# Chunk 0 of the first experts in two column groups, around the fifth tile's turning and the router

## The diff under test

The first 500 columns of chunk 0 (four tiles) are multiplied in front of the fifth tile's turning, when four tiles are in `xT`. Four tiles of the router stand behind that turning, the router's fifth tile behind the wait for the last eviction, and then chunk 0's remaining columns, as groups of 12 and 113 (the bank's border is at 512). The turning of the biases and chunk 1 follow. The products and their sums are the same.

```diff
-            turn_tile("turn3", 3, T - 1, 1 + (T - 1) % 2, (T - 1) // 2)
-
-            def logits(stage, weights, n, turns_done, q=0):
-                pe.wait_ge(xT_ready, XT_TURNED[turns_done])
-                take(stage, q, 0)
-                for t in range(T):
+            def logits(tiles):
+                for t in tiles:
                     for k in range(K):
-                        mm = pe.matmul(slot(q)[0:P, 16 * t:16 * t + n], xT[:, k, t * P:(t + 1) * P], weights[:, k, :],
+                        mm = pe.matmul(slot(3)[0:P, 16 * t:16 * t + NE + 1], xT[:, k, t * P:(t + 1) * P], gate_sb[:, k, :],
                                        start=(k == 0), stop=(k == K - 1))
-                mm.then_inc(full[q], 1)
+                return mm
 
-            def inner(dst_ps, weights, c, rows=128):
+            def inner(dst_ps, weights, c, columns=((0, BANK), (BANK, N - BANK))):
                 for k in range(K):
-                    for o, n in ((0, BANK), (BANK, N - BANK)):
+                    for o, n in columns:
...
+            FIRST_COLUMNS = (T - 1) * P
+            pe.wait_ge(ld_f1[0], 32)
+            pe.wait_ge(xT_ready, XT_TURNED[3] - 1)
+            take("inner1", 0, 0)
+            inner(slot(0), fw1[0], 0, [(0, FIRST_COLUMNS)])
+            turn_tile("turn3", 3, T - 1, 1 + (T - 1) % 2, (T - 1) // 2)
+            pe.wait_ge(ld_gate, 64)
+            take("route1", 3, 0)
+            logits(range(T - 1))
             pe.wait_ge(xT_ready, XT_TURNED[3])
-            inner_chunk(0)
+            logits([T - 1]).then_inc(full[3], 1)
+            inner(slot(0), fw1[0], 0, [(FIRST_COLUMNS, BANK - FIRST_COLUMNS), (BANK, N - BANK)]).then_inc(full[0], 1)
             pe.wait_ge(ld_small, 80)
             take("route1", 2, 0)
             pe.transpose(slot(2)[:, 0:FK], b1r[:, :], ident[0:FK, 0:FK]).then_inc(full[2], 1)
-            pe.wait_ge(ld_gate, 64)
-            logits("route1", gate_sb, NE + 1, 3, 3)
             inner_chunk(1)
```

More of the change, by code:

```diff
@@ L2498, in _ @@
                 turn_tile("turn3", 3, i - 1, 1 + (i - 1) % 2, (i - 1) // 2)
-            turn_tile("turn3", 3, T - 1, 1 + (T - 1) % 2, (T - 1) // 2)
-            def logits(stage, weights, n, turns_done, q=0):
-                pe.wait_ge(xT_ready, XT_TURNED[turns_done])
-                take(stage, q, 0)
-                for t in range(T):
+            def logits(tiles):
+                for t in tiles:
                     for k in range(K):
-                        mm = pe.matmul(slot(q)[0:P, 16 * t:16 * t + n], xT[:, k, t * P:(t + 1) * P], weights[:, k, :],
+                        mm = pe.matmul(slot(3)[0:P, 16 * t:16 * t + NE + 1], xT[:, k, t * P:(t + 1) * P], gate_sb[:, k, :],
                                        start=(k == 0), stop=(k == K - 1))
-                mm.then_inc(full[q], 1)
-            def inner(dst_ps, weights, c, rows=128):
+                return mm
+            def inner(dst_ps, weights, c, columns=((0, BANK), (BANK, N - BANK))):
                 for k in range(K):
-                    for o, n in ((0, BANK), (BANK, N - BANK)):
-                        mm = pe.matmul(dst_ps[0:rows, o:o + n], weights[:, k, c * rows:(c + 1) * rows],
-                                       xT[:, k, o:o + n], start=(k == 0), stop=(k == K - 1))
+                    for o, n in columns:
+                        mm = pe.matmul(dst_ps[:, o:o + n], weights[:, k, c * 128:(c + 1) * 128],
+                                       xT[:, k, o:o + n], start=(k == 0), stop=(k == K - 1), skip_group_check=True)
                 return mm
```

## What the kernel has to compute

```python
v = jnp.clip(x @ v_w + v_b, -V_MAX, V_MAX)
...
logits = x @ gate_w + gate_b
probs = jax.nn.softmax(logits, axis=-1)
topv, topi = jax.lax.top_k(probs, K)
...
h = jax.nn.gelu(jnp.einsum('bnd,edf->bnef', x, w1) + b1)
y = jnp.einsum('bnef,efd->bned', h, w2) + b2
ffn_out = jnp.einsum('bne,bned->bnd', comb, y)
```

## The kernel as it stood

| | before |
|---|---|
| median of 3 runs, us | 1474.32 (1473.06 to 1476.48) |
| the profiled execution's own time, us | 1484.3 |
| its span in the trace, us | 1482.5 |
| mean granted TensorE clock | 0.941 |
| busy, share of the span | PE 91%, VectorE 63%, ScalarE 37%, GpSimd 43% |
| chain that ended last, by engine | PE 73%, VectorE 15%, DMA 4%, ScalarE 3% |
| chunks of the inner products, line 2513, share of that chain | 6% |

### One profiled run, no edit

How to read it: one execution, slowest core, us unless ns; L and a number is a source line. 1 busy time by engine, 2 the same in 40 slices (tenths; PEclk the granted TensorE clock), 3 DMA queues, 4 the chain that set the end, 5 groups by cost and what they waited for, 6 DMA issues and landing times.

```text
span 1482.5 us, 22337 instructions
## 1 busy us (share of the span) xinstructions
PE 1344.4 (91%) x7387; PEld 1087.9 (73%) x7387; DVE 937.2 (63%) x2135; ACT 542.4 (37%) x636; POOL 644.4 (43%) x569
## 2 busy tenths in 40 slices
PE   7988688968999997999999999999989889989991
PEld 5765588545655557999999999999867669556660
DVE  8966898776247445565656656566158874467663
ACT  1011565231110024455554555545147651223330
POOL 7026777776666604433433433333167830121102
PEclk9999798979899997999999999999999989989995
DMA  7960000020270215878778777787579762346625
GB/s 182 70 129 6 2 2 2 2 65 2 52 241 9 66 53 214 298 250 301 268 272 290 269 283 261 281 284 250 147 259 331 250 199 64 117 129 202 197 102 180
DMA packets 112659, 243.84 MB, mean 164 GB/s; under 512 B 30397, under 2 KB 52090, under 8 KB 112492
## 3 DMA queue, kind: packets, MB, share of 16 engines
q1 hardware_dynamic: 77628, 136.46, 31.0%
q0 software_dynamic: 22432, 72.27, 17.3%
q10 hardware_dynamic: 12528, 34.22, 5.9%
HBM read 202.05 MB, written 45.31 MB: 167 GB/s over the span
## 4 chain that ended last, share of the span: by engine, by line
PE 73%; DVE 15%; DMA 4%; ACT 3%; issue 2%; POOL 1%; ACTq 1%; DVEq 0%; POOLq 0%; SPq 0%
PE PS L2595 25%; PE PS L2513 6%; PE PS L2552 5%; PE PS L2798 4%; PE PS L2809 4%; PE PS L2305 4%; PE PS L2654 3%; PE PS L2724 3%; PE PS L2585 3%; PE PS L2482 2%; PE PS L2454 2%; PE PS L2766 2%; DVE e L1281 2%; DVE e L1523 2%; DVE e L1560 1%
## 5 line engine op out<-in xcount | busy, mean ns | idle before, releaser
L814 POOL DMA_INDIRECT xg<-xn_dram,xrow x70 | 116.1, 1658 | 322.9 <-DVEq L1490 271.2
L2595 PE MATMUL PS<-whi,xhi 128*128 128x384 f32 x840 | 221.2, 344 | 1.0 <-ACTq L1072 1.0
L2595 PE MATMUL PS<-whi,xlo 128*128 128x384 f32 x840 | 214.4, 336 | 0.0
L2595 PE MATMUL PS<-wlo,xhi 128*128 128x384 f32 x840 | 213.0, 334 | 0.0
L1281 DVE TENSOR_TENSOR wlo<-raw,whi 128x2304 fp32r<-128x2304 f32 x68 | 175.3, 2578 | 39.0 <-ACTq L1055 33.9
L1053 ACT ACTIVATE whi<-raw 128x2304 fp32r<-128x2304 f32 x68 | 145.0, 2132 | 19.8 <-DMA raw<-in_L_gnn_W_rel 10.9
L2595 PEld LDWEIGHTS PS<-wlo,xhi 128*128 128x128 f32 x840 | 152.2, 188 | 0.0
L2595 PEld LDWEIGHTS PS<-whi,xlo 128*128 128x128 f32 x840 | 151.6, 188 | 0.0
L2595 PEld LDWEIGHTS PS<-whi,xhi 128*128 128x128 f32 x840 | 148.2, 189 | 1.3 <-issue 1.3
L1281 DVE TENSOR_TENSOR xlo<-PS,xhi 128x768 fp32r<-128x768 f32 x70 | 67.1, 958 | 123.5 <-ACTq L1064 118.7
L784 POOL DMA_INDIRECT zidxb<-zrow_dram,idxb x80 | 110.6, 1382 | 29.9 <-issue 29.9
(11 more groups left out here) (437 smaller groups left out, 2511.3 us busy)
## 6 DMA issues: line engine op xcount, KB each, us to landing
raw<-in_L_gnn_W_rel SPq DMA_DIRECT2D x68, 1152.0 KB, 7.8
z_dram<-xn ACTq DMA_DIRECT2D x70, 384.0 KB, 5.8
wroot<-in_L_ffn_w SPq DMA_DIRECT2D x12, 576.0 KB, 5.4
y_dram<-yb ACTq DMA_DIRECT2D x17, 384.0 KB, 3.8
pre<-in_L_ffn_w SPq DMA_DIRECT2D x9, 576.0 KB, 5.1
gw<-in_L_gnn_W SPq DMA_DIRECT2D x2, 2304.0 KB, 27.1
fw<-in_L_ffn_w SPq DMA_DIRECT2D x8, 576.0 KB, 6.3
fw<-in_L_ffn_w SPq DMA_DIRECT2D x1, 4608.0 KB, 18.6
```

The lines of the kernel that those rows point to most:

```text
L814: pool.indirect_dma_start(xg[b][j][:, :], None, xn_dram, bass.IndirectOffsetOnAxis(ap=xrow[:, b, j:j + 1], axis=0)).then_inc(x_gathered[b] ...
L2595: mm = pe.matmul(slot(q)[:, s * BANK:s * BANK + HALF], a[:, k, :], wt[:, k, s * HALF:(s + 1) * HALF], start=(k == 0 and part == 0), stop=( ...
```

## On the chip

Faster: a run takes 0.54% less time than it did.

| | before | after |
|---|---|---|
| median of 6 runs each, us | 1475.21 (1473.06 to 1478.05) | 1468.77 (1464.95 to 1474.48) |
| ratio after to before | | 0.9946, 95% interval 0.9921 to 0.9971 |
| the profiled execution, us (span) | 1484.3 (1482.5) | 1474.5 (1472.6) |
| instructions in the span | 22337 | 22361 |

The change makes the kernel faster by about half a per cent: 6.4 us between the medians, 8.0 us (4.3 to 11.7) by the ratio. The two traces are 9.9 us apart; 0.9 us of that lies ahead of the change.

The account below looks back on a forecast made before the run. TensorE was taken to carry the chain of waits: columns until 368.3 us, turning 369.0, router 376.9, short matmuls 381.3, so chunk 1 starts 4.5 us earlier. Predicted 1469.8 us, range 1467.2 to 1473.0.

Parts of the forecast that it names:

- a gain of 4.5 us: TensorE at chunk 1: starts near 381.5 us instead of 386.04, 4.5 us earlier.
- The first 500 columns run at full clock: First hole, before the fifth tile's turning: twelve matmuls of 500 columns at full clock, about 5.2 us, 363.1 to 368.3.
- The turning falls from 1.50 us to some 0.75: Fifth tile's turning on TensorE: about 1.3 us later, but halved from 1.50 to some 0.75 us, until 369.0.
- The router's 60 matmuls keep their 7.91 us: Router behind the turning: four tiles cover the eviction; its 60 matmuls keep 7.91 us, until 376.9.
- The 24 short matmuls of chunk 0's rest: Chunk 0's remaining 125 columns: 24 short matmuls, bound by weight loads, 0.18 us each at half clock, 4.4 us, until 381.3.
- Chunk 1 stays at half clock with 8.66 us, and the combine weights bring no new wait: Chunk 1 on TensorE: still half clock, 8.66 us; combine weights come about as it ends, so no new wait.
- The gain reaches the end: From chunk 1 into the outer products TensorE stays busy, so the 4.5 us gain should reach the end.
- The strongest way to the other side: Before the first columns: clock falls, they take 10.4 us, chunk 1 starts near 386.7, giving 1475 us; no separate chance given.

Follow-up runs that it names:

- both kernels with half a chunk more: Half a chunk of extra matmuls in front of chunk 2, written over by it: in the changed kernel ratio 0.9967, in the kernel before 0.9988.

## Review

### Why the total was right and its parts were not

The measured gain has two causes. Filling TensorE's two idle holes ahead of chunk 0 is worth 3.0 us: from the fifth head product to chunk 2 it took 41.55 us before and 38.59 after. Within the noise this passes to the end one for one: five kernels that took from 2.9 us less to 3.2 us more up to the outer products end from 8.0 to 1.8 us below the kernel before, in step. The larger part, about 5 us, has nothing to do with the order of the work: the change makes TensorE's program 24 instructions longer ahead of a branch 700 us later, and a wait of 3.4 us just behind that branch, in the message stage of the relational network, disappears (the gap below; in all likelihood a wait for code). With 24 idle instructions put into the kernel before, and nothing else, the gap disappeared as well and the kernel became 4.7 us faster (ratio 0.9968, interval 0.9947 to 0.9989).

Forecast were 1469.8 us and a gain of 4.5 us; 1468.8 us and 6.4 us by the medians came out. Two steps failed. The forecast took the local gain for the whole effect, where some 5 us came from the place of later code. And the local gain itself was too large by 1.5 us: the router and the short matmuls behind it, put at 7.91 and 4.4 us, took 8.31 and 5.29. The two misses go opposite ways, so that the total came within about 1 us of the forecast is luck; with the local gain alone the kernel would have ended near 1472.2 us (1475.21 less 2.96). Point by point:

- *The first 500 columns run at full clock, because the hole shrinks to a microsecond, and take 5.2 us.* Right: 5.27 us at a granted clock of 1.00, after a wait of 1.05 us. With only the router moved, the hole stays and the 60 router matmuls run at 0.50 for 12.41 us.
- *The turning falls from 1.50 us to some 0.75.* Right: 0.64 us.
- *The router's 60 matmuls keep their 7.91 us.* Slightly off: 8.31 us. Before, it began behind a chunk of 625 columns and met the lower clock only in its last 3 us. Now the turning stands between the columns and the router, and the clock falls about 4 us into it.
- *The 24 short matmuls of chunk 0's rest take 0.18 us each, 4.4 us.* Off by size: 5.29 us, 0.22 us each, all at clock 0.50. The price was that of router matmuls of nine columns, and half of these carry 113; that this is the reason was not tested. At a granted clock of 0.97, with the columns alone moved, the same 24 took 2.96 us.
- *Chunk 1 stays at half clock with 8.66 us, and the combine weights bring no new wait.* Right: 8.75 us, and the turned combine weights follow it directly.
- *The gain reaches the end.* Right for the 3.0 us; that more would come was not forecast. The page of before has 15.7 us of idle time for the message stage's matmuls at line 2724 and names only the largest releaser (VectorE, 11.3 us); the 3.4 us of the gap are among the rest.

The strongest way to the other side, the clock falling before the first columns, did not happen.

The two halves of the change are not worth their parts. The columns alone bring nothing up to chunk 2 (41.40 us from the fifth head product, 41.55 before), as the router then starts late and at the lower clock, and takes 12.70 us. The router alone loses 7.7 us up to the outer products that follow the twelve chunks. Together they gain 3 us, since the columns hand the router a high clock and the router covers the eviction.

Shown is that the gap goes and comes with the count of TensorE's instructions ahead of the branch: there with 0 more, gone with 24 and 48, back with 256. The time of arrival does not order the kernels: counted from the fifth head product, the stage begins at 732.2 us before, with the gap, and at 733.6 to 735.2 us, without it, with the columns alone moved and in both kernels with half a chunk more. That a border between blocks of code stands just behind the branch's target is inferred from the counts and from the instruction queue: 37 packets in the five traces without the gap, 38 in the two with it and no instruction more, 39 with it and 256 more. The profile doesn't show addresses.

The Trainium skill (Runtime: NRT & Kernel Launch, Instruction fetch mechanics) says that code comes in blocks of 16 KiB, 256 instructions, and that a taken branch to a block outside those that are held waits for its fetch. The traces agree with the block's size: 0.61 MB came in 37 packets, and a shift of 256 brings the gap back. If the gap is such a wait, its price here is 3.4 to 4.3 us.

That the gap costs more than itself shows in the stage: over all eight traces it takes 117.1 to 121.0 us with the gap and 112.3 to 116.4 without, on average 119.1 and 114.1. The rest of the span behind it differs by less (272.8 to 274.3 us with the gap, 270.5 to 274.4 without). The clock averages 0.77 in the stage's first 15 us in all three traces with the gap and 0.89 to 1.00 in the others; how the 5 us divide between the gap and the lower clock was not separated.

### What to carry to other kernels

When a small edit of an unrolled program moves the end by more than its own stretch, compare later stages for an idle time that the profile puts down to nothing ("issue"), at the first instructions behind a branch; then shift the code there with idle instructions in a place that waits anyway, to tell layout from work. Work moved into a hole should be priced with the clock that it leaves to its successor: the router's 60 short matmuls took 7.9 to 8.3 us behind full columns and 12.4 to 12.7 us behind an idle hole or behind other short ones. Splitting a matmul into short column groups has a price too (here 10.6 us for a chunk in two parts against 8.5 us in one, each partly at the lower clock), so the hole that it fills has to be worth more than this.

### What the runs showed of the hardware

- A wait of 3.4 to 4.3 us on TensorE between two records of one matmul just behind a branch, removed by 24 idle instructions ahead of it and worth about 5 us of the whole time with the lower clock behind it; that it is a wait for code is inferred.
- A wait on a semaphore that is long met isn't free on TensorE: 464 of them, 232 instructions in the trace, kept it from 552.15 us to 577.59 us, 25.4 us, about 0.11 us for an instruction.
- The same 24 short matmuls, of 12 and 113 columns, took 2.96 us at a granted clock of 0.97 and 5.29 us at 0.50.
